# Attention scores of a fused state-space and local-attention block: one 64x64 product for each head instead of a block-diagonal product for each pair of heads

## What was changed

q is kept in a tile `qT` of the same form as `kT`, one sum on GpSimd writes all 128 rows, and VectorE's part (`second_head`), its semaphores and the clearing of `qbd` go. The scores of a pair are two products, rows 0 to 63 into output rows 0 to 63 and rows 64 to 127 into output rows 64 to 127.

```diff
-        qbd = carve(PAIRS * (NWIN + 1) * P).rearrange("p (a w n) -> p a w n", a=PAIRS, w=NWIN + 1)
+        qT = carve3(PAIRS, AW)
...
                 for hp in range(PAIRS):
-                    mm = pe.matmul(ps[:, n % 2, hp * P:(hp + 1) * P], qbd[:, hp, w + 1, :],
-                                   kT[:, hp, w * WIN:(w + 2) * WIN], start=False, stop=True, skip_group_check=True)
+                    for rows in (slice(0, DH), slice(DH, P)):
+                        mm = pe.matmul(ps[rows, n % 2, hp * P:(hp + 1) * P], qT[rows, hp, (w + 1) * WIN:(w + 2) * WIN],
+                                       kT[rows, hp, w * WIN:(w + 2) * WIN], start=False, stop=True, skip_group_check=True)
                 mm.then_inc(s["sim_ps"], 1)
...
                 dve.wait_ge(s["raw_ok"], n + 1)
-                if st % 2 == 0 and n:
-                    dve.wait_ge(s["q_ok"], n // 2)
...
-            def second_head(l, st):
-
-                ch, j = st // BLOCKS, st % BLOCKS
-                q0, (c0, c1) = FCOLS[ch][0], CCOLS[ch]
-                rows, win = slice(DH, P), "p (w i) -> p w i"
-                dve.wait_ge(s["qbd_ok"], 1)
-                dve.wait_ge(s["halves_ok"], STEPS * l + st + 3)
-                dve.tensor_tensor(qbd[rows, j // 2, q0 // WIN:c1 // WIN, WIN:],
-                                  qcos[rows, st % 2, q0 - c0:c1 - c0].rearrange(win, i=WIN),
-                                  qsin[rows, st % 2, q0 - c0:c1 - c0].rearrange(win, i=WIN), ALU.add).then_inc(s["q_ok"], 1)
...
-                    if st % 2:
-                        second_head(l, st - 1)
...
-            pool.memset(qbd, 0.0).then_inc(s["qbd_ok"], 1)
...
-                if j % 2:
-                    pool.tensor_tensor(kT[:, hp, c0:c1], qcos[:, st % 2, 0:c1 - c0], qsin[:, st % 2, 0:c1 - c0], ALU.add)\
-                        .then_inc(s["raw_ok"], 1)
-                else:
-
-                    q0, rows, win = FCOLS[ch][0], slice(0, DH), "p (w i) -> p w i"
-                    pool.wait_ge(s["qbd_ok"], 1)
-                    pool.tensor_tensor(qbd[rows, hp, q0 // WIN:c1 // WIN, 0:WIN],
-                                       qcos[rows, st % 2, q0 - c0:c1 - c0].rearrange(win, i=WIN),
-                                       qsin[rows, st % 2, q0 - c0:c1 - c0].rearrange(win, i=WIN), ALU.add)\
-                        .then_inc(s["raw_ok"], 1)
+                raw_of = kT if j % 2 else qT
+                pool.tensor_tensor(raw_of[:, hp, c0:c1], qcos[:, st % 2, 0:c1 - c0], qsin[:, st % 2, 0:c1 - c0], ALU.add)\
+                    .then_inc(s["raw_ok"], 1)
```

More of the change, by code:

```diff
@@ L307, in adaln_block @@
             mix_ps x1_ok batch_ok
-            ident16_ok qbd_ok w0_in w1_in w0_ok w1_ok hs_ok v_ps v_ok v_moved qk_ps sq_ok ss_ps halves_ok raw_ok
-            norm_log norm_exp norm_min norm_hi norm_rest norm_mid norm_ok inv_ps qcol_ps q_ok k_ok
+            ident16_ok w0_in w1_in w0_ok w1_ok hs_ok v_ps v_ok v_moved qk_ps sq_ok ss_ps halves_ok raw_ok
+            norm_log norm_exp norm_min norm_hi norm_rest norm_mid norm_ok inv_ps qcol_ps k_ok
             sim_ps max_ok exp_ok sum_ok rsum_ok prob_ok pt_ps pt_ok o_ps o_act o_dve wo_ps attn_ok fs_ok
```

## The program it belongs to

```python
def _layer(x, wqkv, qs, ksc, wo, lg, lb, w1, b1, w2, b2):
    h = shift_token(x)
    q, k, v = jnp.split(h @ wqkv, 3, axis=-1)
    q, k, v = (to_heads(q), to_heads(k), to_heads(v))
    q = l2norm(q) * qs
    k = l2norm(k) * ksc
    q, k = rotary_xpos(q, k)
    ...                                  # local_attention:
    sim = jnp.einsum('bhwid,bhwjd->bhwij', bq * 8.0, look_around(bk))
    sim = jnp.where(mask, -jnp.finfo(sim.dtype).max, sim)
    out = jnp.einsum('bhwij,bhwjd->bhwid', softmax(sim), look_around(bv))
    ...
    x = x + o @ wo
    ...                                  # shift_token, layer norm, gated feed-forward
```

## The kernel as it stood

| | |
|---|---|
| median of 3 runs | 540.28 us (539.22 to 540.35) |
| profiled execution | 541.23 us, span of its slowest core 539.1 us |
| busy, share of the span | PE 78%, PE weight load 51%, DVE 80%, ACT 65%, POOL 66% |
| score products, L643 | 144 records of PE, 22.1 us busy, mean 304 ns |
| second head of q, L1256 | on DVE, 456 ns each in the second layer (8 of them) |
| first head of q on POOL, L1484 | 16 of them, mean 835 ns |
| k on POOL, L1478 | 16 of them, mean 1069 ns |

### Profiler output for the unedited kernel

How to read it: one execution, slowest core, us unless ns; L and a number is a source line. 1 busy time by engine, 2 the same in 40 slices (tenths; PEclk the granted TensorE clock), 3 DMA queues, 4 the chain that set the end, 5 groups by cost and what they waited for, 6 DMA issues and landing times. The chain is left out here.

```text
span 539.1 us, 6953 instructions; the slowest of 8 cores (529.3 to 539.1 us)
## 1 busy us (share of the span) xinstructions
PE 423.1 (78%) x1992; PEld 272.9 (51%) x1998; DVE 432.6 (80%) x793; ACT 349.8 (65%) x616; POOL 355.1 (66%) x271
## 2 busy tenths in 40 slices
PE   4979238777777777777777777889978999978996
PEld 2833234433444443344444333468657877657873
DVE  1573889999999999999999999836777846677833
ACT  2105528888888888888888888831566733536731
POOL 1340569999999999999999999642433323343320
PEclk9989668999999999999999999996997999997998
DMA  8700624333333333333333332006030000030000
GB/s 232 189 1 21 271 99 142 123 117 118 117 131 134 125 119 119 117 120 136 129 124 117 119 117 78 2 0 214 1 80 0 1 1 1 2 78 1 1 1 22
DMA packets 15963, 47.45 MB, mean 88 GB/s; under 512 B 2147, under 2 KB 4886, under 8 KB 15542
## 3 DMA queue, kind: packets, MB, share of 16 engines
q1 hardware_dynamic: 15670, 46.56, 26.1%
q0 software_dynamic: 256, 0.46, 0.6%
HBM read 44.80 MB, written 0.57 MB: 84 GB/s over the span
## 5 line engine op out<-in xcount | busy, mean ns | idle before, releaser
L1441 POOL TENSOR_TENSOR arena<-arena 128x836 f32<-128x836 f32 x128 | 253.2, 2038 | 8.7 <-DVE arena L1119 8.7
L1161 DVE TENSOR_TENSOR_SCAN arena<-ps,arena 128x580 f32<-128x580 f32 x128 | 181.8, 1420 | 2.4
L816 ACT ACTIVATE ps<-arena 128x1024 f32<-128x1024 f32 x128 | 143.3, 1119 | 47.8 <-DVE arena L1161 33.1
L532 PE MATMUL ps<-ident,arena 128*128 128x128 f32 x512 | 82.4, 284 | 70.0 <-DVE arena L1161 54.2
L539 PE MATMUL ps<-arena,ident 128*128 128x512 f32 x256 | 132.1, 599 | 0.7 <-ACT arena L826 0.7
L532 PEld LDWEIGHTS ps<-ident,arena 128*128 128x128 f32 x512 | 55.0, 143 | 132.4 <-DVE arena L1161 105.9
L826 ACT ACTIVATE arena<-ps,arena 128x256 f32<-128x256 f32 x256 | 104.8, 459 | 1.3 <-PE ps L532 1.2
L1152 DVE SCALAR_TENSOR_TENSOR arena<-ps,arena 128x444 f32<-128x444 f32 x128 | 76.1, 595 | 0.6 <-DVE arena L1144 0.6
L1493 POOL TENSOR_TENSOR arena<-arena 128x512 f32<-128x512 f32 x18 | 19.3, 1073 | 44.8 <-DVE arena L1294 41.8
L539 PEld LDWEIGHTS ps<-arena,ident 128*128 128x128 f32 x256 | 39.2, 193 | 1.4 <-ACT arena L826 1.4
L546 PEld LDWEIGHTS ps<-arena,ident 128*128 128x128 f32 x128 | 24.1, 188 | 30.9 <-issue 23.3
(11 more groups left out here) (201 smaller groups left out, 608.5 us busy)
## 6 DMA issues: line engine op xcount, KB each, us to landing
arena<-b_rows SPq DMA_DIRECT2D x64, 512.0 KB, 3.6
arena<-c_rows SPq DMA_DIRECT2D x1, 2176.0 KB, 13.5
arena<-arena SPq DMA_DIRECT2D x4, 512.0 KB, 5.6
first_weights<-in_k_tables SPq DMA_DIRECT2D x1, 1280.0 KB
arena<-in_k_tables SPq DMA_DIRECT2D x1, 1280.0 KB
first_weights<-in_ffn_wqkv SPq DMA_DIRECT2D x1, 768.0 KB
arena<-in_ffn_wqkv SPq DMA_DIRECT2D x1, 768.0 KB
xT<-in_x SPq DMA_DIRECT2D x1, 512.0 KB, 4.6
```

The source lines that it names most:

```text
L532: mm = pe.transpose(bank[:, b * DI + m * P:b * DI + (m + 1) * P], hst[G % STATES][:, m, tokens], ident[:])
L816: act.activation(decay(m), steps[:, m, :], ACT.Exp, scale=A[:, m, G:G + 1]).then_inc(s["da_ok"], 1)
L1161: dve.tensor_tensor_scan(hst[G % STATES][:, m, :], decay(m)[:, WARM:], dBu[G % 3][:, m, WARM:], start[:, G % 2, m:m + 1], ALU.mult, ALU.ad ...
L1441: pool.tensor_tensor(dBu[G % 3][:, m, EARLY:], du[:, m, EARLY:], B_row[G % ROWS_B][:, EARLY:], ALU.mult)\
```

## Measured

New time over old: 1.0061, so slower.

The changed kernel took 543.67 us (median of 5 runs) against 540.35 us for the kernel before: ratio 1.0061, 95% interval 1.0043 to 1.0079, so slower by 3.3 us, and by 2.3 to 4.3 us at the ends of the interval.

The account below looks back on a forecast made before the run. The prediction took TensorE to set the order where the score matmuls act. It summed 540.3 + 4.9 (12 longer windows) - 1.4 (VectorE's saving) = 543.8 us, with a range of 538.6 to 554.5 us.

Parts of the forecast that it names:

- TensorE sets the order of the windows, and a corner record costs its tile as much as a full one: Second layer's attention, 490 to 508 us: waits run on TensorE; each corner record still costs 0.11 us of its tile.
- The instructions start in order: Score step: only one head's second record overlaps the other's first; a head pair takes 0.22 us, plus 0.11 at the end.
- a rival: Score step: free shape changes and full tile overlap leave only VectorE's saving, 538.9 us; any faster result had chance 0.25.
- Two changes of shape, 0.3 us a window: Around each window's scores: two array shape changes cost 0.3 us together, from 0.74 against 0.54 us after half-width products.
- 12 windows on the path, at 0.4 us each, +4.9 us: Score steps of both layers: 12 counted on the chain of waits, each 0.4 us longer, +4.9 us.
- VectorE's second head gone, -1.4 us in two layers: End of each projection: VectorE no longer writes the second head, 0.49 us twice; 0.7 us saved a layer, 1.4 in all.
- GpSimd's sum of q grows to 1.17 us: Projection: GpSimd's sum on all rows grows from 0.86 to about 1.17 us, off the end that is waited for.
- The sum: Whole kernel: 540.3 + 4.9 - 1.4 = 543.8 us; slower given chance 0.63.

## Looking back

### Why the time came out as forecast, and which step of the forecast failed

The main cause of the 3.3 us is that TensorE changes its tiling (the shape in which its array is used) twice in every window, from the full array to the 64x64 corners and back. At full clock the changed kernel takes 2.72 us a window and the kernel before 2.44, 0.28 us more; with the corner products alone put into the kernel before it was 2.72 as well, and with only the new preparation of q and full-size products it was 2.44. Between the latter kernel and the changed one lie 1.4 us from the first to the last score step of each layer, and another 0.2 us behind the last one, 3.2 us in all.

- *TensorE sets the order of the windows, and a corner record costs its tile as much as a full one.* Right, nearly. The records of one tile follow each other 0.10 us apart in the corners, and 0.11 us in the full form.
- *The instructions start in order, so that of two heads only the second record of one overlaps the first of the other, and each step ends with one record, 0.11 us, that nothing covers.* This step failed. The two corners run side by side completely. One count by slice of the changed kernel's core 1, score products alone (us, busy and records of PE and PEld, clock, DMA share, GB/s), shows both first records in one slice of 0.04 us, and both second ones within a slice of 0.03 us, where the count goes from 2 in flight to 4:

```profile
497.30:497.34 0.04, 0.02 (x2) 0.02 (x2) 1.00 0.00 0
497.34:497.47 0.13, 0.13 (x2) 0.13 (x4) 1.00 0.00 0
497.47:497.50 0.03, 0.03 (x4) 0.03 (x4) 1.00 0.00 0
```

  They start 7 ns apart (497.322 and 497.329), so the upper head's first record does not wait for the lower head's second (497.482). With the upper heads' products left out the score products took 1.01 us, with them 1.02. The forecast had full overlap only in a rival, together with changes of shape that cost nothing; the overlap came true, the free changes didn't. The kernel before already had this in its trace: its query-norm products (L617), which go in turn to output rows 0 to 63 and 64 to 127, start in pairs 7 ns apart (473.288 and 473.295 us), and the pairs follow each other by about 0.05 us.
  The Trainium skill, "TensorE: Matmul & The Clock Gate", The mechanism, has tiles start about 4 ns apart, close to the 7 ns here. It also has products strictly in queue order; with all lower heads queued first, an upper record started ahead of three lower ones that stood before it (told from the spacing of the records, since the trace doesn't name the tile), so here the measurement decides.
- *Two changes of shape, 0.3 us a window, read off the 0.2 us behind the small half-width products.* Right, and it carries the whole loss of a window, not three quarters of it. In the trace the first corner record starts 0.31 us after the mask's (0.22 before), the first full record 0.20 us after the last corner one (0.11 before), and on each side the second record follows the first 0.05 us later than usual: 0.09 + 0.05 + 0.09 + 0.05 = 0.28, which is what the pitch shows. Cutting the mask product in four pieces, which makes eight changes instead of two, raised a window to 3.49 us, against 2.66 where the same four pieces stood between full-size products. The Trainium skill, "TensorEngine Tiling (Array Packing)", Key Properties, says that changing the tiling mode, other than going from tile to tile, drains the array. The gaps of 0.09 us at each change fit that; what fills them the trace doesn't show.
- *12 windows on the path, at 0.4 us each, +4.9 us.* The count was fair; with 0.28 instead of 0.4 us it gives 3.4, and 3.2 were measured between the two kernels that differ in this alone.
- *VectorE's second head gone, -1.4 us in two layers.* 0.57 us in the first layer's projection, and 0.64 in the second's (36.82 us with the new preparation and full-size products against 37.46, neither with half clock in it): -1.2. Right, slightly oversized.
- *GpSimd's sum of q grows to 1.17 us.* Wrong, harmlessly: at the end of the projection it takes 0.86 us (see the last section).
- *Not in the forecast: the clock.* A stretch at half clock moved into the second layer's projection (38.54 instead of 36.82 us, +1.7) and others became shorter in the second layer's windows and behind the last of them. Over the whole attention part they nearly cancel: it grew by 1.7 us, the two terms above make 2.0, and so -0.3 is left for the clock. The new preparation of q isn't their cause: with it and full-size products no core had half clock there. It was there with the corner products alone (40.87 us), and with a mask cut in pieces between full-size products (38.94 us), and not on four of the eight cores with eight changes of shape a window (36.75; 40.06 on the other four), nor, with the upper heads' products left out, on the four cores that had a mean clock of 0.94 (36.91). So what puts the stretch there stays open.
- *The sum.* Worked out: +3.2 - 1.2 - 0.3 = 1.7 us, which is what the attention part shows (168.7 to 170.4 us). The measured 3.3 us has 1.6 us more, so that the forecast would have been about 1.8 us too high without it: that it was hit is luck. What this 1.6 us is stays open, but little speaks for an effect of the change. The two traced executions themselves lie only 2.4 us apart (541.23 and 543.67), since that of the kernel before was 0.9 us above its median. In them the first projection product started 1.3 us later after the change (median of cores, 364.1 and 365.5), in a part that the edit leaves alone and where the cores of one run lie 8 us apart; in three other kernels with the same new preparation of q it started at 361.5, 362.9 and 363.9 us.

### What to carry to other kernels

Two heads in two diagonal 64x64 tiles of the array take the time of one (1.02 against 1.01 us for a window's products), but one full-size block-diagonal product does the same (0.89 us), so nothing is gained in time on TensorE; only the work of building the block-diagonal form is saved. The corner form pays its 0.3 us every time that the queue goes from full-size products to corners and back. So alternate the tiles in the queue (1.02 us a step; one tile after the other, 1.51), and don't mix in full-size products (3.49 against 2.72 us a window). Putting more corner products behind each other should share out the 0.3 us, but no run here tried more than eight. The simpler preparation by itself was worth 1.2 us here, less than half of what two changes of tiling in each of 18 windows cost.

### What the runs showed of the hardware that was not expected

GpSimd and VectorE got in each other's way, and the one that began later paid. In the kernel before, GpSimd's sum of k, 128x320, took 1.17 us where VectorE's sum of the second head, whose two inputs and output all lie in SBUF, had begun just ahead of it. VectorE's sum began at 480.08 us and took 0.49; GpSimd's is:

```profile
480.13 1.17 POOL L1478 TENSOR_TENSOR arena<-arena 128x320 f32<-128x320 f32 x1 [0.62 <-DVE arena L1218]
```

After the change the same sum takes 0.86 us beside VectorE's multiply with one input in PSUM (it began at 484.13 us). Over all column widths, the mean of GpSimd's 32 sums of q and k is 821 ns after the change; before, 16 sums on 128 rows had a mean of 1069 and 16 on 64 rows one of 835. The Trainium skill, "GPSIMD Engine Reference", Specifications, names contention with VectorE instructions that have two SBUF inputs; these rows agree, at 0.3 us on 0.86. It goes the other way where GpSimd's sum has begun first. In the changed kernel:

```profile
470.88 0.86 POOL L1463 TENSOR_TENSOR arena<-arena 128x320 f32<-128x320 f32 x1 [2.37 <-DVE arena L1217]
471.17 0.86 DVE L1230 TENSOR_TENSOR arena<-arena 96x260 f32<-96x260 f32 x1
```

GpSimd keeps its 0.86 us, and VectorE's product of two SBUF inputs takes 0.86 us; the same line on 96x320 takes 0.49 us with GpSimd idle (at 487.30 us).

Leaving out the upper heads' score products, half of them, made the windows slower, since the clock stayed at half for longer. Stretches by window (us, busy and records of PE, PEld, DVE, ACT and POOL, then the clock, DMA share, GB/s) of core 1, lower heads alone:

```profile
494.00:496.00 2.00, 2.00 (x10) 1.38 (x9) 1.05 (x4) 1.53 (x5) 0.80 (x1) 0.50 0.03 8
496.00:498.00 2.00, 2.00 (x10) 1.67 (x9) 0.86 (x2) 0.63 (x3) 0.24 (x1) 0.50 0.00 0
```

and of core 1 of the changed kernel at the same place:

```profile
492.00:494.00 2.00, 2.00 (x18) 1.67 (x17) 0.93 (x3) 0.00 (x0) 1.04 (x1) 0.51 0.00 0
494.00:496.00 2.00, 2.00 (x24) 1.51 (x23) 1.68 (x5) 1.50 (x4) 0.43 (x1) 1.00 0.00 0
```

From the first to the last score step of the second layer it was 25.8 us in the first kernel and 22.8 in the second; the clock was at half from 486.6 to 500.3 us in the first, and from 490.6 to 494.0 us in the second. PE is busy the whole time in the rows of both, with 10 records in 2 us at half clock in the first and 18 in the second; why the clock stays down for longer was not tried.
